# Gated cross-attention with a mixture of experts on eight cores: combine weights turned earlier, expert 5 weighed a pair earlier, the last weight loads placed among broadcasts, x added on VectorE

## Chip, cores and metric

The kernel runs on all 8 NeuronCores of one Trainium2 chip, two of the sixteen batches on each, with the same weights on all of them. The metric is the time of one execution in microseconds on the device, that of the slowest core.

## What is computed

Each of 16 batches has 128 tokens of width 128 and a context of 77 keys. With g a given gate and LN a layer norm without gain:

```
x = x + tanh(g_xattn) * cross_attention(LN(x), ctx)      # 16 heads of 8, RMS norm on q and k, softmax over 77 keys
x = x + tanh(g_ffn) * mixture(LN(x))

mixture(y):
    probs = softmax(y @ Wg + bg)                  # 8 experts, the best 2 are kept, normalised
    out = 0
    for e in range(8):
        h = silu(y @ W1[e] + b1[e]) * (y @ W3[e] + b3[e])   # 512 wide
        out += combine[..., e] * (h @ W2[e] + b2[e])
    return out
```

Every expert is computed for every token; the combine weight of an expert that is not picked is zero.

## The kernel before, in words

A core holds T = 256 tokens (two batches). The first part, to about 29 us, is the attention. The rest, with which the change deals, is the mixture. Each expert's 512 hidden rows are four blocks of 128; two blocks make a pair, so there are 16 pairs, t = 0 to 15, and expert e owns pairs 2e and 2e + 1. For every pair TensorE makes an up half (W1) and a gate half (W3), 128 x 512 each, and later a down product (W2) that adds to the expert's bank `y_ps[e]`. Expert 0 uses plain fp32 matmuls (line 707, one logical matmul is two passes in the trace). For experts 1 to 7 each operand is split into a high and a low part in fp32r, and a product is three matmuls (lines 702, 703, 704): high by high, low by high, high by low.

The engines share a pair thus. ScalarE makes the silu of the up half (line 411), casts the high part of the hidden product (`high`, line 422) and casts the high parts of weights (`split_hi`, line 326), one weight piece to a pair. VectorE makes the hidden product from gate half, bias and silu (`hidden`, line 638), and for the odd pairs and pair 14 the low part (`low`, line 648). GpSimd makes the low part for the other pairs (line 307) and the low parts of weights (line 268). Engines run their own lists in program order and wait for each other by semaphores.

TensorE's list in the mixture is the loop over t at its end: `up_gate(t + 3)`, then `down(t)`. Between them, at t == 1, stand the two transposes that turn the combine weights `cw` (tokens by experts) into `cT_ps` (experts by tokens, line 935). They wait for the last of eleven routing steps on VectorE and for the silu of pair 2, whose up half has the same bank. ScalarE copies the result to `cT` (line 437), in its list behind pair 2's silu and cast and ahead of pair 3's silu. `up_gate(5)` has to wait for pair 3's silu, as both use one bank. At t == 2 TensorE waits for `cT` and adds the b2 term to `acc_ps`; `base_full` says so.

SyncE (SP) issues all large transfers, in the order of its list. First come the inputs, then 24 weight pieces of 256 KB by the list `LOADS` (line 67), each issued once the piece three places ahead of it has landed (`AHEAD`). Behind them: wait for `cT`, store it to `c_rows` in HBM (line 249), wait for that, and read it back as eight broadcasts over all partitions (line 254), one for each expert, each from the third on after the one two before it has landed.

VectorE combines. `weigh(e)` (line 671) multiplies the expert's bank by its broadcast weights, and waits for the down product and the broadcast; `add(e)` (line 680) adds the result to `acc_ps`. Six of these couples follow the hidden product and low part of the pairs listed in `ADDED`; expert 6's stands behind the loop, and expert 7 is weighed in two halves (lines 658, 663). The down product of an expert from 2 on may begin only when the expert two before it was weighed, since they share a bank. The starting value of `acc_ps` is x, written by an identity matmul (line 845), then the attention's projection, then the b2 term; `add(0)` waits for `base_full`. At t == 15 VectorE's list is: low 14, hidden 15, weigh 5, add 5, then expert 6, then expert 7.

Of the kernel before, what the change touches and what calls it, by code (L numbers as in the profile page):

```python
# [8 lines left out]
NB = BATCHES // CORES  # L9
# [8 lines left out]
EXPERTS = 8  # L18
# [14 lines left out]
NCH = 3  # L33
# [30 lines left out]

FIRST_STEPS, STEPS = 6, 3
EARLY_CASTS = 2
LOADS = [(1, 0), (1, 1), (0, 0), (0, 1), (0, 2), (1, 2)] + [(e, k) for e in range(2, EXPERTS) for k in range(NCH)]
AHEAD = 3
ADDED = (6, 7, 9, 11, 13, 15)


def piece(k):
# [13 lines left out]
def build(nc, in_a, in_b, in_g, in_w, c_rows, out):  # L86
# [3 lines left out]
    with ExitStack() as stack:  # L90
# [3 lines left out]
        def sem(name):  # L94
            return stack.enter_context(nc.semaphore(name))
# [107 lines left out]
        up_full, gate_full, silu_done, h_done, hh_done, hl_done, down_done = (  # L203
            sem(n) for n in ("up_full", "gate_full", "silu_done", "h_done", "hh_done", "hl_done", "down_done"))
        y_read, acc_done, out_ready = (sem(n) for n in ("y_read", "acc_done", "out_ready"))
        rows_out = sem("rows_out")
        c_in = [sem(f"c_in{e}") for e in range(EXPERTS)]

        ROUTED = 11
# [25 lines left out]
        @block.sync  # L235
        def _(sp):
            sp.dma_start(a_sb[:, 0:XT_AT], in_a[:, 0:XT_AT]).then_inc(a_in, 16)  # L237
            sp.dma_start(a_sb[:, XT_AT:A_W], in_a[:, XT_AT:A_W]).then_inc(xT_in, 16)  # L238
            sp.dma_start(b_sb[:, :], in_b[:, 0:WP_AT]).then_inc(b_in, 16)  # L239
            for i in range(BLK):  # L240
                sp.dma_start(wp_sb[rows(i), :], in_b[:, WP_AT:B_W].rearrange("(r i d) c -> i r d c", r=ROWG, i=BLK)[i]  # L241
                             ).then_inc(wp_in, 16)
            for n, (e, k) in enumerate(LOADS):
                if n >= AHEAD:
                    ahead_e, ahead_k = LOADS[n - AHEAD]
                    sp.wait_ge(w_in[ahead_e][ahead_k], 16)
                sp.dma_start(w_raw[:, e, piece(k)], in_w[e, :, piece(k)]).then_inc(w_in[e][k], 16)  # L247
            sp.wait_ge(cT_done, 1)
            sp.dma_start(c_rows, cT[:, :]).then_inc(rows_out, 16)
            sp.wait_ge(rows_out, 16)  # L250
            for e in range(EXPERTS):
                if e >= 2:
                    sp.wait_ge(c_in[e - 2], 16)
                sp.dma_start(cbc[:, e, :], c_rows[e:e + 1, :].to_broadcast([P, T])).then_inc(c_in[e], 16)
            sp.wait_ge(out_ready, NB)
            sp.dma_start(out, acc[:, :]).then_inc(out_done, 16)
            sp.wait_ge(out_done, 16)
# [182 lines left out]
        def _(dve):  # L440
# [233 lines left out]
            def add(e):  # L674
                dve.wait_ge(y_read, e + 1)
                if e == 0:
                    dve.wait_ge(base_full, 1)
                else:
                    dve.wait_ge(acc_done, e)
                ve.tensor_tensor(acc_ps if e < EXPERTS - 2 else acc[:, :], acc_ps, yt[:, e % 2, :],  # L680
                                 ALU.add).then_inc(acc_done, 1)

            router_steps(FIRST_STEPS)
            for t in range(PAIRS):
                if t == PAIRS - 1:
                    low(t - 1)
                hidden(t)
                if on_vector(t - 1) and t < PAIRS - 1:
                    low(t - 1)
                if t in ADDED:  # L690
                    weigh(ADDED.index(t))
                    add(ADDED.index(t))

# [5 lines left out]
        def _(pe):  # L699
# [142 lines left out]
                weighted(1, r)  # L842
            attended(0)
            centered(1)
            mm(acc_ps, ident, xT, stop=False, skip_group_check=True)
            attended(1)
            pe.wait_ge(wpg_done, 1)
            for b in range(NB):
                mm(acc_ps[:, cols(b)], wpg[:, :], oT[:, b, :], start=False, stop=False, skip_group_check=True)
            turn_x2(0)  # L850
            warm(WARM["x2"], SPARE)

# [20 lines left out]
            first(1, 0, 1)  # L873
            first(1, 1, 1)

            def up_gate(t):
                e = t // EP
                if t == EP:
# [3 lines left out]
                if t % EP == 0 and e > 0:  # L882
# [2 lines left out]
                        pe.wait_ge(hi1_done, 1)  # L885
                    pe.wait_ge(lo_done[e], 2)
                for m, (dst, full) in enumerate(((up[t], up_full), (gate[t], gate_full))):
                    if m == 0 and t > 2:
                        pe.wait_ge(silu_done, 2 * before(t) + 2)
                    elif m == 1 and on_vector(t - 3):  # L890
                        pe.wait_ge(low_done, (t - 3 - EP) // 2 + 1)
                    elif m == 1 and t > 2:
                        pe.wait_ge(h_done, 2 * (t - 3) + 2)
                    for k in range(2):
                        c = m * FF + (2 * (t % EP) + k) * P
                        ins = three(dst[:, k * T:(k + 1) * T], w_hi[:, slot(e), c:c + P], w_lo[:, slot(e), c:c + P],
                                    x2h[:, :], x2l[:, :])
                    ins.then_inc(full, 1)
# [29 lines left out]
            for t in range(PAIRS):  # L928
                if t + LAG < PAIRS:
                    up_gate(t + LAG)  # L930
                if t == 1:
                    pe.wait_ge(route_step, ROUTED)
                    pe.wait_ge(silu_done, 6)
                    for b in range(NB):
                        ins = nc.tensor.transpose(cT_ps[:, cols(b)], cw[:, b, :], ident)
                    ins.then_inc(cT_full, 1)
                if t == 2:
                    pe.wait_ge(cT_done, 1)
                down(t)
# [65 lines left out]
```

## Time and profile before

| | |
|---|---|
| median of 3 runs | 70.63 us (70.63 to 70.75) |
| the profiled execution | 70.7 us |
| its span on the slowest core (7) | 69.1 us |
| spans of cores 0 to 7 | 69.0, 68.0, 68.8, 68.7, 68.7, 68.5, 68.4, 69.1 us |
| TensorE busy (matmul) | 60.7 us, 88% |
| VectorE, ScalarE, GpSimd busy | 43.0, 45.1, 39.0 us |
| moved by DMA | 8.21 MB, mean 119 GB/s |
| weight pieces | 24 of 256 KB, median 3.9 us from issue to landing |
| broadcasts | 8 of 128 KB, median 3.1 us |

The span is the time from the first to the last instruction of a core; the execution's own time is 1.6 us longer than the longest span. Matmuls overlap, so the time from start to start tells their pace better than their duration does. A duration that stands beside "x2" or "x4" covers that many instructions. A bracket at the end of a timeline row is the idle time of the engine just before it, and what ended it.

### The profile page before, as it was taken

Reading aid. Unit: us, or ns where it says so; the run is one execution under the profiler, and the core shown is the slowest. Engines: PE = TensorE matmul, PEld = TensorE weight load, DVE = VectorE, ACT = ScalarE, POOL = GpSimd, SP = SyncE. Lnnn points to the kernel's source line nnn. Section 1 sums busy time; section 2 is a strip of 40 time slices with the busy share of each in tenths; the row PEclk is TensorE's granted clock in tenths of the full one; section 3 lists DMA queues with packets and bytes.
Section 4 is the critical chain, followed back from the end, with each engine's and each line's share of the span. In section 5 each row is a group of like instructions: output and inputs, shape, how many; then the busy total and the mean of one; then the engine's idle time right before and its main releaser. Section 6 shows DMA issues by size and latency. Waiting matters only on the chain.

```text
span 69.1 us, 1986 instructions; the slowest of 8 cores (68.0 to 69.1 us)
## 1 busy us (share of the span) xinstructions
PE 60.7 (88%) x551; PEld 51.9 (75%) x551; DVE 43.0 (62%) x132; ACT 45.1 (65%) x107; POOL 39.0 (56%) x45
## 2 busy tenths in 40 slices
PE   0799997999999889999997999399999999998910
PEld 0679943246697678999986889299999999997800
DVE  2923697872534642778925767487677786789650
ACT  1648849864590576599959999919888777572000
POOL 4900064700590359967944999999989794700000
PEclk9999999999999999999999999999999999999999
DMA  0763844877878885689971602251415000000002
GB/s 0 173 121 64 284 151 146 235 200 202 204 180 197 237 199 134 159 211 266 158 286 63 160 5 87 69 112 53 142 39 125 5 0 0 0 0 9 0 0 76
DMA packets 5499, 8.21 MB, mean 119 GB/s; under 512 B 744, under 2 KB 2288, under 8 KB 5488
## 3 DMA queue, kind: packets, MB, share of 16 engines
q1 hardware_dynamic: 5344, 8.07, 44.0%
q8 instruction: 5, 0.08, 0.6%
q14 instruction: 6, 0.05, 0.2%
q10 hardware_dynamic: 144, 0.00, 0.1%
HBM read 7.93 MB, written 0.14 MB: 117 GB/s over the span
## 4 chain that ended last, share of the span: by engine, by line
DMA 53%; PE 29%; SPq 8%; DVE 3%; issue 3%; DVEq 0%
DMA w_raw<-in_w 45%; PE bank L702 10%; PE bank L704 9%; PE bank L703 9%; DMA wide<-c_rows 5%; SPq L241 4%; DMA c_rows<-cT 4%; SPq L247 2%; PE bank L707 1%; DVE early L671 1%; DVE wide L638 1%; SPq L239 1%; DVE early L663 1%; SPq L238 1%; SPq L237 1%
## 5 line engine op out<-in xcount | busy, mean ns | idle before, releaser
L268 POOL TENSOR_TENSOR w_lo<-w_raw,w_hi 128x512 fp32r<-128x512 f32 (+1 forms) x21 | 26.0, 1266 | 6.2 <-DVE w_hi L549 4.4
L702 PE MATMUL bank<-x2h,w_hi 128*128 128x256 f32 x56 | 16.1, 288 | 0.5 <-ACT wide L411 0.5
L411 ACT ACTIVATE wide<-bank,b_sb 128x256 f32<-128x256 f32 x32 | 13.4, 471 | 4.7 <-PE bank L704 4.5
L703 PE MATMUL bank<-x2h,w_lo 128*128 128x256 f32 x56 | 15.6, 279 | 0.0
L704 PE MATMUL bank<-x2l,w_hi 128*128 128x256 f32 x56 | 15.6, 279 | 0.0
L702 PEld LDWEIGHTS bank<-x2h,w_hi 128*128 128x128 f32 x56 | 10.6, 188 | 1.2 <-issue 1.2
L326 ACT CAST w_hi<-w_raw 128x512 fp32r<-128x512 f32 (+1 forms) x19 | 11.4, 612 | 0.0
L703 PEld LDWEIGHTS bank<-x2h,w_lo 128*128 128x128 f32 x56 | 10.5, 188 | 0.0
L704 PEld LDWEIGHTS bank<-x2l,w_hi 128*128 128x128 f32 x56 | 10.5, 188 | 0.0
L307 POOL TENSOR_TENSOR hl<-wide,hh 128x512 fp32r<-128x512 f32 (+1 forms) x7 | 7.9, 1141 | 3.8 <-ACT hh L422 3.8
L638 DVE SCALAR_TENSOR_TENSOR wide<-bank,b_sb,wide 128x256 f32<-128x256 f32 x18 | 7.9, 479 | 3.1 <-ACT wide L411 1.8
L702 PE MATMUL bank<-hh,w_hi 128*128 128x256 f32 x26 | 7.6, 292 | 1.4 <-DVE early L671 1.4
L638 DVE SCALAR_TENSOR_TENSOR bank<-bank,b_sb,wide 128x256 f32<-128x256 f32 x14 | 6.2, 487 | 4.1 <-PE bank L704 2.3
L704 PE MATMUL bank<-hl,w_hi 128*128 128x256 f32 x26 | 7.4, 284 | 0.0
L703 PE MATMUL bank<-hh,w_lo 128*128 128x256 f32 x26 | 7.3, 282 | 0.0
L707 PE MATMUL bank<-filler 128*128 128x256 f32 (+1 forms) x12 | 5.2, 589 | 2.2 <-DVE bias_k L458 2.2
L702 PEld LDWEIGHTS bank<-hh,w_hi 128*128 128x128 f32 x26 | 4.9, 190 | 1.9 <-issue 1.8
L364 ACT ACTIVATE wide<-bank 77x512 f32<-77x512 f32 x8 | 4.3, 591 | 2.4 <-PE bank L707 2.4
L707 PEld LDWEIGHTS bank<-filler 128*128 128x128 f32 x12 | 2.9, 259 | 3.5 <-issue 3.1
L648 DVE TENSOR_TENSOR hl<-bank,hh 128x512 fp32r<-128x512 f32 x7 | 4.8, 685 | 0.3 <-ACT hh L422 0.3
L704 PEld LDWEIGHTS bank<-hl,w_hi 128*128 128x128 f32 x26 | 4.9, 189 | 0.0
L703 PEld LDWEIGHTS bank<-hh,w_lo 128*128 128x128 f32 x26 | 4.9, 188 | 0.0
(147 smaller groups left out, 110.2 us busy)
## 6 DMA issues: line engine op xcount, KB each, us to landing
w_raw<-in_w SPq DMA_DIRECT2D x24, 256.0 KB, 3.9
wide<-c_rows SPq DMA_DIRECT2D x8, 128.0 KB, 3.1
a_sb<-in_a SPq DMA_DIRECT2D x1, 270.0 KB, 3.0
a_sb<-in_a SPq DMA_DIRECT2D x1, 128.0 KB, 3.0
out_T<-early SPq DMA_DIRECT2D x1, 128.0 KB, 1.7
b_sb<-in_b SPq DMA_DIRECT2D x1, 116.0 KB, 4.5
wp_sb<-in_b SPq DMA_DIRECT2D x4, 16.0 KB
gates<-in_g ACTq DMA_DIRECT2D x1, 1.0 KB, 3.2
```

The source lines that it names most:

```text
L241: sp.dma_start(wp_sb[rows(i), :], in_b[:, WP_AT:B_W].rearrange("(r i d) c -> i r d c", r=ROWG, i=BLK)[i]).then_inc(wp_in, 16)
L268: nc.gpsimd.tensor_tensor(w_lo[:, slot(e), s], w_raw[:, e, s], w_hi[:, slot(e), s].bitcast(f32), ALU.subtract).then_inc(lo_done[e], 1)
L307: nc.gpsimd.tensor_tensor(hl[:, t % HB, s], hf[:, t % FFB, s], hh[:, t % HB, s].bitcast(f32), ALU.subtract).then_inc(hl_done, units)
L326: nc.scalar.copy(w_hi[:, slot(e), s], w_raw[:, e, s]).then_inc(hi_done[e], 1)
L364: nc.scalar.activation(probs[:, b, r, :], score[b][r][0:KEYS, :], ACT.Exp).then_inc(probs_done, 1)
L411: nc.scalar.activation(hf[:, t % FFB, k * T:(k + 1) * T], up[t][:, k * T:(k + 1) * T], ACT.Silu, bias=b1[:, 2 * t + k:2 * t + k + 1]).then ...
L638: ve.scalar_tensor_tensor(out=gate[t][:, s] if on_vector(t) else hf[:, t % FFB, s], in0=gate[t][:, s], scalar=b3[:, 2 * t + k:2 * t + k + ...
L648: ve.tensor_tensor(hl[:, t % HB, :], gate[t][:, :], hh[:, t % HB, :].bitcast(f32), ALU.subtract).then_inc(low_done, 1)
L702: nc.tensor.matmul(dst, a_hi, b_hi, start=start, stop=False)
L703: nc.tensor.matmul(dst, a_lo, b_hi, start=False, stop=False)
L704: return nc.tensor.matmul(dst, a_hi, b_lo, start=False, stop=stop)
L707: return nc.tensor.matmul(dst, a, b, start=start, stop=stop, **more)
```

## The change

The diff makes four edits. `turn_weights()` moves the two transposes from behind `up_gate(4)` to between the up and the gate half of pair 4. The three weight pieces of expert 7 leave `LOADS` and are issued behind the broadcasts of experts 1, 2 and 3, without a wait of their own. x is no longer written by the identity matmul; VectorE adds it to `acc_ps` after pair 5's hidden product (`add_x`), once `base_full` is there, and `add(0)` waits for that; the first projection matmul now starts the bank. In `ADDED` the last entry is 14 in place of 15, so expert 5 is weighed and added behind low 13 and ahead of low 14 and hidden 15.

```diff
--- before.py
+++ after.py
@@ -64,9 +64,10 @@

 FIRST_STEPS, STEPS = 6, 3
 EARLY_CASTS = 2
-LOADS = [(1, 0), (1, 1), (0, 0), (0, 1), (0, 2), (1, 2)] + [(e, k) for e in range(2, EXPERTS) for k in range(NCH)]
+LOADS = [(1, 0), (1, 1), (0, 0), (0, 1), (0, 2), (1, 2)] + [(e, k) for e in range(2, EXPERTS - 1) for k in range(NCH)]
 AHEAD = 3
-ADDED = (6, 7, 9, 11, 13, 15)
+LAST_LOADS = (1, 2, 3)
+ADDED = (6, 7, 9, 11, 13, 14)


 def piece(k):
@@ -203,7 +204,7 @@
         up_full, gate_full, silu_done, h_done, hh_done, hl_done, down_done = (
             sem(n) for n in ("up_full", "gate_full", "silu_done", "h_done", "hh_done", "hl_done", "down_done"))
         y_read, acc_done, out_ready = (sem(n) for n in ("y_read", "acc_done", "out_ready"))
-        rows_out = sem("rows_out")
+        rows_out, x_added = sem("rows_out"), sem("x_added")
         c_in = [sem(f"c_in{e}") for e in range(EXPERTS)]

         ROUTED = 11
@@ -240,11 +241,14 @@
             for i in range(BLK):
                 sp.dma_start(wp_sb[rows(i), :], in_b[:, WP_AT:B_W].rearrange("(r i d) c -> i r d c", r=ROWG, i=BLK)[i]
                              ).then_inc(wp_in, 16)
+            def load(e, k):
+                sp.dma_start(w_raw[:, e, piece(k)], in_w[e, :, piece(k)]).then_inc(w_in[e][k], 16)
+
             for n, (e, k) in enumerate(LOADS):
                 if n >= AHEAD:
                     ahead_e, ahead_k = LOADS[n - AHEAD]
                     sp.wait_ge(w_in[ahead_e][ahead_k], 16)
-                sp.dma_start(w_raw[:, e, piece(k)], in_w[e, :, piece(k)]).then_inc(w_in[e][k], 16)
+                load(e, k)
             sp.wait_ge(cT_done, 1)
             sp.dma_start(c_rows, cT[:, :]).then_inc(rows_out, 16)
             sp.wait_ge(rows_out, 16)
@@ -252,6 +256,8 @@
                 if e >= 2:
                     sp.wait_ge(c_in[e - 2], 16)
                 sp.dma_start(cbc[:, e, :], c_rows[e:e + 1, :].to_broadcast([P, T])).then_inc(c_in[e], 16)
+                if e in LAST_LOADS:
+                    load(EXPERTS - 1, LAST_LOADS.index(e))
             sp.wait_ge(out_ready, NB)
             sp.dma_start(out, acc[:, :]).then_inc(out_done, 16)
             sp.wait_ge(out_done, 16)
@@ -674,11 +680,15 @@
             def add(e):
                 dve.wait_ge(y_read, e + 1)
                 if e == 0:
-                    dve.wait_ge(base_full, 1)
+                    dve.wait_ge(x_added, 1)
                 else:
                     dve.wait_ge(acc_done, e)
                 ve.tensor_tensor(acc_ps if e < EXPERTS - 2 else acc[:, :], acc_ps, yt[:, e % 2, :],
                                  ALU.add).then_inc(acc_done, 1)
+
+            def add_x():
+                dve.wait_ge(base_full, 1)
+                ve.tensor_tensor(acc_ps, acc_ps, xT, ALU.add).then_inc(x_added, 1)

             router_steps(FIRST_STEPS)
             for t in range(PAIRS):
@@ -687,6 +697,8 @@
                 hidden(t)
                 if on_vector(t - 1) and t < PAIRS - 1:
                     low(t - 1)
+                if t == ADDED[0] - 1:
+                    add_x()
                 if t in ADDED:
                     weigh(ADDED.index(t))
                     add(ADDED.index(t))
@@ -842,11 +854,10 @@
                 weighted(1, r)
             attended(0)
             centered(1)
-            mm(acc_ps, ident, xT, stop=False, skip_group_check=True)
             attended(1)
             pe.wait_ge(wpg_done, 1)
             for b in range(NB):
-                mm(acc_ps[:, cols(b)], wpg[:, :], oT[:, b, :], start=False, stop=False, skip_group_check=True)
+                mm(acc_ps[:, cols(b)], wpg[:, :], oT[:, b, :], start=(b == 0), stop=False, skip_group_check=True)
             turn_x2(0)
             warm(WARM["x2"], SPARE)

@@ -872,6 +883,13 @@
             first(1, 1, 0)
             first(1, 0, 1)
             first(1, 1, 1)
+
+            def turn_weights():
+                pe.wait_ge(route_step, ROUTED)
+                pe.wait_ge(silu_done, 6)
+                for b in range(NB):
+                    ins = nc.tensor.transpose(cT_ps[:, cols(b)], cw[:, b, :], ident)
+                ins.then_inc(cT_full, 1)

             def up_gate(t):
                 e = t // EP
@@ -885,6 +903,8 @@
                         pe.wait_ge(hi1_done, 1)
                     pe.wait_ge(lo_done[e], 2)
                 for m, (dst, full) in enumerate(((up[t], up_full), (gate[t], gate_full))):
+                    if m == 1 and t == EP + 2:
+                        turn_weights()
                     if m == 0 and t > 2:
                         pe.wait_ge(silu_done, 2 * before(t) + 2)
                     elif m == 1 and on_vector(t - 3):
@@ -928,12 +948,6 @@
             for t in range(PAIRS):
                 if t + LAG < PAIRS:
                     up_gate(t + LAG)
-                if t == 1:
-                    pe.wait_ge(route_step, ROUTED)
-                    pe.wait_ge(silu_done, 6)
-                    for b in range(NB):
-                        ins = nc.tensor.transpose(cT_ps[:, cols(b)], cw[:, b, :], ident)
-                    ins.then_inc(cT_full, 1)
                 if t == 2:
                     pe.wait_ge(cT_done, 1)
                 down(t)
```

## Rows read from the trace of the kernel before

**Rows 1.** Span and mean granted TensorE clock, cores 0, 7 and die 0.
```profile
core 0: 69.0 us, clock 1.000
...
core 7: 69.1 us, clock 1.000
die 0 (median of its cores): 68.7 us, clock 0.999
```

**Rows 2.** Chain that ended last, core 7, 20 to 45 us: start, us, what.
```profile
31.67 5.74 DMA w_raw<-in_w
...
37.89 2.54 DMA c_rows<-cT
...
40.49 3.62 DMA wide<-c_rows
```

**Rows 3.** Timeline, core 7: start, us, engine, line, operation, [idle before, releaser].
```profile
44.20 0.42 DVE L671 TENSOR_TENSOR early<-bank,wide 128x256 f32<-128x256 f32 x1 [0.78 <-DMA wide<-c_rows]
...
44.87 0.36 PE L702 MATMUL bank<-hh,w_hi 128*128 128x256 f32 x1 [1.04 <-DVE early L671]
```

**Rows 4.** Timeline, core 0, PE, 33 to 45.5 us.
```profile
33.76 1.02 PE L707 MATMUL bank<-wide,w_raw 128*128 128x256 f32 x4
34.44 0.47 PE L702 MATMUL bank<-x2h,w_hi 128*128 128x256 f32 x1
...
35.33 0.28 PE L702 MATMUL bank<-x2h,w_hi 128*128 128x256 f32 x1
...
36.04 0.38 PE L935 MATMUL bank<-ident_sb,cw 128*8 128x128 f32 x2
36.26 1.03 PE L707 MATMUL bank<-wide,w_raw 128*128 128x256 f32 x4
37.74 0.36 PE L702 MATMUL bank<-x2h,w_hi 128*128 128x256 f32 x1 [0.46 <-ACT wide L411]
...
44.76 0.35 PE L702 MATMUL bank<-hh,w_hi 128*128 128x256 f32 x1 [0.17 <-issue]
```

**Rows 5.** Timeline, core 0, ACT, 33 to 49 us.
```profile
34.27 0.87 ACT L411 ACTIVATE wide<-bank,b_sb 128x256 f32<-128x256 f32 x2
...
36.51 0.36 ACT L437 COPY cT<-bank 8x256 f32<-8x256 f32 x1 [0.86 <-PE bank L935]
36.78 0.81 ACT L411 ACTIVATE wide<-bank,b_sb 128x256 f32<-128x256 f32 x2
```

**Rows 6.** Timeline, core 0, PE and others, 62 to 70 us.
```profile
63.26 0.28 PE L704 MATMUL bank<-hl,w_hi 128*128 128x256 f32 x1
...
63.93 0.36 PE L702 MATMUL bank<-hh,w_hi 128*128 128x256 f32 x1 [0.38 <-DVE early L671]
```

**Rows 7.** Timeline, core 0, DVE, 33 to 49 us.
```profile
42.66 0.88 DVE L638 SCALAR_TENSOR_TENSOR wide<-bank,b_sb,wide 128x256 f32<-128x256 f32 x2 [0.87 <-ACT wide L411]
...
44.09 0.41 DVE L671 TENSOR_TENSOR early<-bank,wide 128x256 f32<-128x256 f32 x1
```

**Rows 8.** Timeline, core 0, POOL, 30 to 52 us.
```profile
43.18 1.31 POOL L307 TENSOR_TENSOR hl<-wide,hh 128x512 fp32r<-128x512 f32 x1
```

**Rows 9.** Timeline, core 0, ACT, 47 to 60 us.
```profile
49.95 0.63 ACT L326 CAST w_hi<-w_raw 128x512 fp32r<-128x512 f32 x1
```

**Rows 10.** Timeline, core 0, PE, 22.5 to 26.5 us.
```profile
23.76 0.68 PE L707 MATMUL bank<-a_sb,ident_sb 128*128 128x256 f32 x2
24.73 0.46 PE L707 MATMUL bank<-wpc,oT 128*128 128x128 f32 x2 [0.29 <-DVE oT L545]
```

**Rows 11.** Timeline, core 0, DVE, 50 to 66 us.
```profile
61.87 0.69 DVE L648 TENSOR_TENSOR hl<-bank,hh 128x512 fp32r<-128x512 f32 x1 [0.26 <-ACT hh L422]
62.48 0.87 DVE L638 SCALAR_TENSOR_TENSOR wide<-bank,b_sb,wide 128x256 f32<-128x256 f32 x2
63.26 0.41 DVE L671 TENSOR_TENSOR early<-bank,wide 128x256 f32<-128x256 f32 x1
63.85 0.43 DVE L680 TENSOR_TENSOR bank<-bank,early 128x256 f32<-128x256 f32 x1 [0.17 <-DVE early L671]
```

## The prediction

> **What bounds the kernel now.** I read the spans of the cores first, then the chain of waits of the slowest one, then the timelines of single engines. Two cores are level at the end, core 7 with 69.1 us and core 0 with 69.0 [rows 1], and they are late for different reasons. So the sum has to be made for both.
>
> On core 7 the chain runs through transfers [rows 2]. The load of the last piece of expert 6 takes 5.74 us and lands at 37.41. Only then does SP get through its list of weight loads and store the combine weights (2.54 us), and expert 0's broadcast takes another 3.62 us. VectorE sits idle for 0.78 us before it can weigh expert 0, and TensorE 1.04 us before the down product of expert 2 that needs the bank [rows 3]. From there TensorE runs without a gap to the last pairs.
>
> Core 0 has no such wait. There TensorE pauses 0.46 us in front of pair 5's up half, and what ends the pause is ScalarE's silu of pair 3 [rows 4]. ScalarE had been free since 35.65 (the cast after silu 2), but its next instruction is the copy of the turned combine weights, which waited 0.86 us for the transposes; silu 3 follows it at 36.78 [rows 5]. From that silu on, ScalarE works in an unbroken row up to the down product at 44.76, so its delay is handed on. The second pause is near the end: 0.38 us before the down product of pair 14, released by the weighing of expert 5 on VectorE [rows 6].
>
> **The turn moved forward (first step).** The two transposes start at 36.04; the six matmuls of pair 4's gate half ahead of them take 36.04 - 35.33 = 0.71 us [rows 4]. The new place is thus 35.33. Their waits: silu 2 ends at 34.27 + 0.87 = 35.14, with 0.15 us from ScalarE's end to TensorE's start (37.59 to 37.74) 35.29, so 0.04 us are spare [rows 4, 5]; the routing steps are done before that silu is. The copy and silu 3 then start 0.71 us earlier, silu 3 ends at 36.88, and pair 5's up half could start at 37.03. TensorE itself pays one more change between kinds of matmul: the first six after the fp32 passes took 35.33 - 34.44 = 0.89 us where six others took 0.71, so 0.18. Pair 1's down passes start at 36.44 instead of 36.26 and fill 34.44 - 33.76 = 0.68 us, to 37.12 [rows 4]. Pair 5 begins at 37.12 instead of 37.74: 0.62 us earlier for TensorE, 0.71 for ScalarE and all that follows it.
>
> Which of the two counts is read at expert 2's down product (44.76). TensorE idled 0.17 us in front of it, so with its 0.62 it is ready at 43.97. VectorE's weighing of expert 0 ends at 44.50 and GpSimd's low part of pair 4 at 44.49 [rows 7, 8]; both hang on ScalarE's row and come 0.71 earlier, which makes 44.50 - 0.71 + 0.26 (the latency of the same rows) = 44.05. I take 0.71; the ends of this term are 0, if the switch or a later wait swallows it, and 0.75.
>
> **The last loads behind two broadcasts (second step).** SP then stands free when the combine weights are copied. On core 0 it already did, and VectorE did not wait for the broadcast there [rows 7]; both ends shift by the same 0.71, so nothing is gained or lost. On core 7 the store goes out at 36.16 at the latest (core 0's time of the copy, 36.87, less 0.71). With the same 2.54 and 3.62 us and 0.1 for issues, expert 0's broadcast has landed by 42.4. VectorE would want it at 44.20 - 0.78 - 0.71 = 42.71. So core 7 gains 1.49 us here and drops behind core 0. The store now goes out behind the piece that lands at 37.41; counted from that landing with the same durations it would be 37.41 + 2.54 + 3.62 = 43.6, which is the other bound [rows 2]: core 7 would then lose 0.9 of the 1.49 and still stand at 68.0, level with core 0. I take 42.4, as a store that was issued 1.3 us ahead of a landing should not need its whole 2.54 behind it. By the Trainium skill (DMA: Bandwidth & Descriptors, section Queues, rings and completion order) descriptors on a DMA engine are consumed in ring order and a completion count lands only after the earlier writes of that engine. That rule makes a rival below.
>
> The loads that moved now compete with broadcasts 2 to 7. Each issue is SP's alone and is hidden in its waits for landings; if it weren't, broadcast 2 and those behind it would slide by the three issues. VectorE wants them a pair or two apart from pair 9 on, and waited for none but the first. Expert 7's first piece is cast by ScalarE at 49.95 [rows 9]; issued after the second broadcast at about 39.5 (36.16 + 2.54 and the issues), with 5.74 us, the longest load in these rows, it lands by 45.3. Nothing lost; if that cover is gone, ScalarE's whole row slides by the lateness.
>
> **x on VectorE (third step).** The identity matmul (0.68 us) leaves TensorE, but it ran while TensorE waited for VectorE's oT: 0.29 us of waiting were left [rows 10]. Gain 0, from the row. The pause grows to 0.29 + 0.68 = 0.97 us at most. The new addition has the size of those that VectorE does anyway (0.41 us for the weighing [rows 7]) and stands behind pair 5's hidden product, in front of a wait of 0.87 us for ScalarE [rows 7]. Cost 0; without that cover 0.41, and weighing 0, the low part of pair 5 and pair 6's product are queued behind it. Expert 0's add now waits for the x add, which precedes it by a whole pair. The first of the two projection matmuls opens the bank in place of the identity matmul, at no cost.
>
> **Expert 5 weighed a pair earlier (fourth step).** Today VectorE does low 14 at 61.87, hidden 15 at 62.48, weighing 5 at 63.26 [rows 11]. Pair 14's down product starts at 63.93; TensorE would be free at 63.26 + 0.12 = 63.38 [rows 6]. Now weighing and add 5 come after low 13, which ends at about 61.61 (0.26 before 61.87). With the durations of weighing 5 and its add, and a start 0.08 before the end of the one ahead as in these rows, they run from 61.53 to 61.53 + 0.41 + 0.17 + 0.43 = 62.54 [rows 11], and low 14 from 62.46 to 63.15, 0.59 late. With the 0.26 of latency the down product starts at 63.41, not 63.93. I take 0.50 us gained. What is late next is low 14 itself, 0.03 to 0.05 us behind TensorE. Hidden 15 ends at 62.48 + 0.59 + 0.87 = 63.94, before pair 15's passes begin (63.43 and six matmuls of 0.12, 64.15). Expert 6's weighing and add (1.01 us more) end at 64.95, before those passes (1.03 us, as in [rows 4]) do at 65.18. Ends: 0 and 0.55 (63.38 itself).
>
> **Sum.** Core 0: 69.0 - 0.71 - 0.50 = 67.8. Core 7: 69.1 - 1.49 - 0.50 = 67.1. The profiled execution took 70.7 for a span of 69.1, so 1.6 lie around it: 67.8 + 1.6 = 69.4. The median of the runs (70.63) is 0.07 lower, which is within the rounding: 69.4.
>
> **Rivals.**
> The fifth pair gives nothing (0.11): the transposes wait, with only 0.04 us spare, or TensorE's switch pushes more than 0.18. For: the thin margin. Against: every term has a row. Core 0 keeps 0.50: 70.1.
> The tail gives nothing (0.10): low 14, now 0.59 us later, becomes the wait that the weighing was. Against: the latency would have to be 0.76 us, not 0.26. Time 69.9.
> The store is still held on a core like 7 (0.05): it goes out while the piece that lands at 37.41 and those ahead of it are under way, and if they hold the store and then the first broadcast up to the old landing at 44.10, core 7 gains 0.50 alone: 68.6 + 1.6 = 70.2. Against: that takes 1.4 us more than the 42.7 at which the broadcast is wanted, with less in the queue than before. This is what the skill's rule of the ring order, above, would have to do.
> Late last weights (0.03): ScalarE waits 1.2 us at the cast of 49.95, and the gain is gone: 70.6. The cast will want the piece at 48.7, so this takes a landing at 49.9, 10 us after issue, where 5.74 is the longest.
> Slower (0.06): TensorE's clock. Its pause before the second attention product grows from 0.29 to as much as 0.97 us. If the clock were then granted at 1.2 GHz, the work from 24.73 to 30 would run at half speed: up to 5.3 us more, 69.4 + 5.3 = 74.7; from 1.4 us on it ends slower than now. For: nothing protects the place. Against: core 7 has a TensorE wait of 1.04 us and a mean clock of 1.000 [rows 1, 3]. The Trainium skill (TensorE: Matmul & The Clock Gate, section What's actually happening) says that the array's clock is throttled by default and released by activity.
>
> **How the numbers follow.** The forecast has 0.65. A measurement can tell about 0.2% (0.14 us) from no change. Faster: 0.65 + 0.11 + 0.10 + 0.05 = 0.91; within 0.2%: the late weights, 0.03; slower: 0.06. The low end: core 0 is the latest of eight and the median of its die stands at 68.7 [rows 1]; with the larger ends of both terms 68.7 - 0.75 - 0.55 + 1.6 = 69.0. The high end takes in the rivals up to 70.2, which leaves 0.09 outside and something for the forecast's own error.
>
> **What would show it.** Right: the cT copy and silu 3 begin 0.7 us earlier on every core; no pause before pair 5's up half beyond 0.1; no DVE wait for a broadcast; the x add in the gap before pair 6's product; low 14 after add 5 and a pause under 0.1 before pair 14's down product; spans near 67.8 with clock 1.000. Wrong: a pause that stays at pair 5 or pair 14, a ScalarE wait on w_raw near 49, or a granted clock below 1 after 24 us.

## The result and the profile after

The changed kernel took 71.19, 71.32, 73.28 and 79.65 us in four executions, a median of **72.3 us**. The kernel before takes 70.69 us (70.63 to 70.81, 4 executions). The ratio is 1.0077, with a 95% interval of 1.0046 to 1.0109: slower by 0.8%, where 69.4 us was forecast. The ratio rests on the two shorter ones, since in the others cores ran at a mean clock of 0.95 and 0.8, so what is to be explained is 71.2; these two have one or two cores at 0.972 to 0.974 too, where the profiled execution before has none below 0.99, so the ratio contains what that clock costs.

The spans say something else at first sight. Seven of eight cores lie between 67.5 and 68.6 us, below the 69.0 and 69.1 of before [rows 1].

```profile
core 0: 68.3 us, clock 1.000
...
core 4: 69.2 us, clock 0.972
...
core 7: 68.6 us, clock 0.995
die 0 (median of its cores): 68.2 us, clock 1.000
```

So three things have to be found: why core 4 is longer than the rest, why the others gained 0.5 us and not 1.3, and why 71.19 - 69.2 = 2.0 us now lie outside the longest span, where 1.6 did.

**The timeline of TensorE on core 0** answers to [rows 4, 6, 10]. The line numbers have moved: 702 to 704 are now 714 to 716, 707 is 719, 935 is 891.

```profile
24.32 0.46 PE L719 MATMUL bank<-wpc,oT 128*128 128x128 f32 x2 [0.83 <-DVE oT L551]
...
34.93 0.38 PE L891 MATMUL bank<-ident_sb,cw 128*8 128x128 f32 x2
...
36.63 0.38 PE L714 MATMUL bank<-x2h,w_hi 128*128 128x256 f32 x1
...
44.00 0.36 PE L714 MATMUL bank<-hh,w_hi 128*128 128x256 f32 x1 [0.52 <-DVE early L677]
...
62.50 0.28 PE L716 MATMUL bank<-hl,w_hi 128*128 128x256 f32 x1
62.62 0.28 PE L714 MATMUL bank<-hh,w_hi 128*128 128x256 f32 x1
```

Cores start their mixture at different times, so I count from the second attention product (24.73 on core 0 before, 24.32 now). The transposes stand at 11.31 before and at 10.61 now: 0.70 earlier. Pair 5's up half has no pause ahead of it any more and starts 0.70 earlier (13.01 to 12.31), not 0.62: the six matmuls of pair 4's gate half take 0.81 us behind the transposes (35.06 to 35.87), where the prediction had 0.89. But the down product of expert 2 stands at 44.76 - 24.73 = 20.03 before and at 44.00 - 24.32 = 19.68 now. Only 0.35 of the 0.70 has got through, and a pause of 0.52, released by the weighing of expert 0, stands in front of it. At the end, pair 14's down product (62.62) follows the matmul ahead of it by 0.12. From the down product of expert 2 to the issue of the output it was 66.98 - 44.76 = 22.22 us and is 65.59 - 44.00 = 21.59. SyncE's rows for that issue on core 0, before and after:

```profile
66.98 0.34 SPq L256 DMA_DIRECT2D out_T<-early  x1
```

```profile
65.59 0.34 SPq L262 DMA_DIRECT2D out_T<-early  x1
```

ScalarE's timeline shows the copy and silu 3 moved as well, 0.70 earlier by the same count (11.78 to 11.08 and 12.05 to 11.35):

```profile
35.40 0.36 ACT L443 COPY cT<-bank 8x256 f32<-8x256 f32 x1 [0.16 <-PE bank L891]
35.67 0.82 ACT L417 ACTIVATE wide<-bank,b_sb 128x256 f32<-128x256 f32 x2
```

**The timeline of VectorE on core 0** has the lost 0.35:

```profile
40.58 0.42 DVE L691 TENSOR_TENSOR bank<-bank,a_sb 128x256 f32<-128x256 f32 x1
41.55 0.88 DVE L644 SCALAR_TENSOR_TENSOR wide<-bank,b_sb,wide 128x256 f32<-128x256 f32 x2 [0.54 <-ACT wide L417]
42.73 0.69 DVE L654 TENSOR_TENSOR hl<-bank,hh 128x512 fp32r<-128x512 f32 x1 [0.30 <-issue]
43.33 0.41 DVE L677 TENSOR_TENSOR early<-bank,wide 128x256 f32<-128x256 f32 x1
...
60.76 0.41 DVE L677 TENSOR_TENSOR early<-bank,wide 128x256 f32<-128x256 f32 x1
61.35 0.43 DVE L686 TENSOR_TENSOR bank<-bank,early 128x256 f32<-128x256 f32 x1 [0.17 <-DVE early L677]
61.69 0.68 DVE L654 TENSOR_TENSOR hl<-bank,hh 128x512 fp32r<-128x512 f32 x1
```

The x add (40.58) lies in the gap in front of pair 6's hidden product, which shrinks from 0.87 to 0.54, as foreseen. But in front of low 5 there is an idle 0.30 us put down to "issue": no other engine is waited for. Low 5 starts 1.18 us after the hidden product ahead of it. Before, low 5 began 0.82 behind that product, with no pause, between the two instructions of [rows 7]:

```profile
43.48 0.69 DVE L648 TENSOR_TENSOR hl<-bank,hh 128x512 fp32r<-128x512 f32 x1
```

**The output.** SyncE's waits for the landed output take 1.4 or 1.6 us in both kernels, and what is behind them differs. On core 5 the span ends 68.5 - 66.25 = 2.25 us after the issue of the output before, of which the wait is 1.6: 0.65 left. Now it is 67.5 - 65.01 = 2.49, wait 1.4: 1.1 left. Core 0 has 0.6 (2.02 - 1.4) and 1.1 (2.71 - 1.6). The DMA table of core 0 tells what else differs. Before, then after:

```profile
q14 instruction: 6, 0.05, 0.2%
```

```profile
q14 instruction: 5, 0.04, 0.2%
```

(Columns: packets, MB, share.) And the wait of core 0 that was taken off above, in the view of waits (us in total, times, longest):

```profile
SPq L263 <- DMA out_T<-early: 1.6, 1, 1.6
```

One packet of 8 KB, a piece of instructions, is no longer fetched within the span. By its record it has moved from 51.6 us to 68.6, after SyncE's last instruction.

**Core 4.** Stretches of time of core 4, then one of the same of core 0. Columns: busy time with the number of instructions of PE, PEld, DVE, ACT and POOL, then the granted clock, the DMA share and GB/s.

```profile
24.00:25.00 1.00, 0.62 (x3) 0.65 (x4) 0.48 (x2) 0.18 (x1) 0.37 (x1) 0.72 0.81 193
25.00:27.00 2.00, 1.88 (x9) 1.62 (x9) 0.55 (x2) 1.23 (x5) 1.30 (x2) 0.50 0.83 242
27.00:28.00 1.00, 1.00 (x7) 1.00 (x7) 0.00 (x0) 0.46 (x1) 1.00 (x2) 0.57 0.73 121
28.00:30.00 2.00, 2.00 (x18) 1.92 (x17) 1.02 (x6) 0.92 (x3) 1.22 (x2) 1.00 0.89 239
```

```profile
25.00:27.00 2.00, 1.66 (x12) 1.18 (x11) 0.69 (x3) 1.57 (x5) 1.61 (x2) 1.00 0.71 193
```

TensorE's timeline on core 4 at the start of it, and the down product of expert 2:

```profile
24.38 0.71 PE L719 MATMUL bank<-wpc,oT 128*128 128x128 f32 x2 [0.83 <-DVE oT L551]
...
45.15 0.35 PE L714 MATMUL bank<-hh,w_hi 128*128 128x256 f32 x1 [0.53 <-DVE early L677]
```

Core 4 is granted half the clock, 1.2 instead of 2.4 GHz, from the end of the pause on (24.4) to 27.9 us. The first two matmuls behind the pause take 0.71 us on it and 0.46 on core 0. Its down product of expert 2 stands 45.15 - 24.38 = 20.77 us behind the second attention product, 1.1 later than on core 0 (19.68). The pause is 0.83 us on five cores and 0.99 on three; core 4, one of the five, is the only one whose clock fell there.

### The profile page after: what moved, and what is told of

Its sections match the earlier page's. It is cut to its first block, busy times and chain, and to the rows that moved or that the text cites. A ratio compares the mean times of both kernels' runs of the same rounds, so it can differ in the third digit from the quotient of the medians.

```text
span 69.2 us, 1981 instructions; the slowest of 8 cores (67.5 to 69.2 us)
## 1 busy us (share of the span) xinstructions
PE 61.7 (89%) x549; PEld 53.6 (77%) x549; DVE 43.2 (62%) x133; ACT 45.3 (65%) x107; POOL 39.0 (56%) x45
## 4 chain that ended last, share of the span: by engine, by line
PE 76%; issue 6%; ACT 6%; DVE 6%; ACTq 0%; DVEq 0%
PE bank L719 40%; PE bank L714 11%; PE bank L716 11%; PE bank L715 11%; ACT wide L417 3%; ACT hh L428 2%; DVE rden L548 1%; DVE wide L644 1%; PE bank L764 1%; DVE filler L459 1%; PE bank L726 1%; DVE early L677 1%; DVE early L669 1%; ACT w_hi L332 1%; PE bank L807 1%
```

## The experiments

The theory after the result was four separate losses, three from the third step and one from the second. TensorE's longer pause costs clock on a core (about 0.6 us of the execution: core 4's 69.2 against the next, 68.6). Two more items in VectorE's list move a fixed pause of that engine into the open (0.36). Three waits fewer in SyncE's list do the same at its end (0.5). And 0.35 us lie outside the span. The main rival: the x add itself, as work on VectorE or as a write to a bank, is the cause of the first, second and fourth.

By "a disturbed core" I mean one whose mean clock is below 0.98 (0.968 to 0.976 mostly). The kernel before has one in 9 of the 51 executions that ran beside these experiments, and takes 71.8 to 71.9 us in eight of the nine (73.4 in the other).

**e1_filler**, the changed kernel with a matmul without use in the place that the identity matmul left:
```diff
             centered(1)
+            hold((2 * P,), bank[3])
             attended(1)
```


> The changed kernel with one filler matmul of the same shape (fp32, 128x256, two passes) where the identity matmul stood; x is still added on VectorE. Clock theory: the pause of 0.83 us ahead of the second attention product lets some core fall to 1.2 GHz; filled, it is 0.3 us as before, no core shows a clock below 1 between 23 and 30 us, the spread between executions goes, and the slowest span is about 68.6 instead of 69.2 (time about 70.6). Schedule theory (the time was lost to later waits alone): the clock goes up but the time stays at 71.2. Both theories leave the SP pause of 0.46 us at the end as it is.

Measured: 70.55 us (12 executions, 70.27 to 71.84), ratio 0.9965 (0.9939 to 0.9992). The pause is as short as before:

```profile
23.90 0.46 PE L719 MATMUL bank<-wpc,oT 128*128 128x128 f32 x2 [0.30 <-DVE oT L551]
```

The eight undisturbed executions lie at 70.27 to 70.6. Four of twelve have a disturbed core; of the changed kernel, four of four had. In the profiled one the clock falls at another place, core 6 at 17.7 us. So the filled pause takes away most of the first loss, 0.6 us, and none of the others: distance 19.68, the end and the 1.9 us outside stay. The spread between executions, which was expected to go, stayed.

**e2_sp_waits**, the changed kernel with the number of items in SyncE's list restored, by waits that were met long ago:
```diff
+            for k in range(3):
+                sp.wait_ge(w_in[EXPERTS - 1][k], 16)
             sp.wait_ge(out_ready, NB)
```


> The changed kernel with three waits added to SP's list ahead of its wait for the result, on semaphores that are long up (the landings of expert 7's pieces); they restore the number of instructions that SP had. Position theory: SP pauses between its items 75 and 76 wherever those fall; with three more items the pause lies in its long wait for the result, the 0.46 us between the landed output and the drain shrink to 0.06, the late 8 KB instruction fetch goes from 68 us to about 50, and the time falls by 0.5 us in the span and 0.4 outside it: 70.3 if the clock falls on a core as it did. Rival: the pause belongs to the end of the program; it stays 0.46 and the time stays 71.2.

Measured: 70.98 us (10 executions), ratio 1.0043 (1.0014 to 1.0072). Core 0 issues its output at 65.53 and ends at 67.5: 2.0 us, less the wait of 1.4 us leaves 0.6, as before. The sixth packet is back:

```profile
65.53 0.34 SPq L264 DMA_DIRECT2D out_T<-early  x1
```

```profile
q14 instruction: 6, 0.05, 0.2%
```

Three waits that wait for nothing take 0.5 us from the end of the span: from the output's issue on it was 2.46 to 2.71 us on the eight cores and is 1.97 to 2.21, of which the wait is 1.4 to 1.6 in both. The 0.4 us that were expected outside the span did not come, 1.9 to 2.0 stay there, so the 70.3 us forecast for this run was missed. The pause of TensorE is long here, and nine of ten executions have a disturbed core (0.974 or 0.975); the profiled one is the tenth, so no trace shows where their clock fell.

**e3_x_on_pe**, the third step alone undone: x by the identity matmul again.
```diff
             centered(1)
+            mm(acc_ps, ident, xT, stop=False, skip_group_check=True)
             attended(1)
...
-                if t == ADDED[0] - 1:
-                    add_x()
```


> The changed kernel with its third step undone: x by the identity matmul, no x add on VectorE. Clock and position theories: the clock stays 1.0 between 23 and 30 us (0.6 us on the slowest core), and VectorE's pause of 0.37 us at its items 186 and 187 falls behind the issue of pair 5's low part again, so the down product of expert 2 starts 0.36 us earlier relative to the second attention product (19.3 us after it instead of 19.7); SP's end pause stays. Time about 70.2. Rival, that the shift of VectorE's low part is contention with ScalarE or PSUM and not its place in the list: 19.7 stays.

Measured: 70.08 us (69.7 to 70.98, 4 executions), ratio 0.9892 (0.982 to 0.9964). The down product of expert 2 is at 43.69 - 24.36 = 19.33; VectorE's pause in front of low 5 is gone; 1.6 us lie outside the span. The 0.5 us of SyncE stay (core 0: 67.8 - 65.28 - 1.4 = 1.1). So VectorE's pause and the time outside hang on this step, and no clock fell behind TensorE's pause, which is short again. But the profiled execution, the longest of the four, has a core whose clock fell without the long pause. Core 5, and core 0 in the same stretch:

```profile
18.00:21.00 3.00, 3.00 (x44) 1.79 (x40) 0.73 (x3) 1.15 (x3) 2.46 (x2) 0.50 0.78 213
```

```profile
18.00:21.00 3.00, 3.00 (x104) 2.64 (x100) 1.12 (x4) 2.22 (x5) 2.52 (x2) 1.00 0.87 242
```

**e4_all_three**, everything of the change kept, x add on VectorE too, with the filler, SyncE's three waits and one more wait in VectorE's list:
```diff
             def add_x():
                 dve.wait_ge(base_full, 1)
+                dve.wait_ge(base_full, 1)
                 ve.tensor_tensor(acc_ps, acc_ps, xT, ALU.add).then_inc(x_added, 1)
```


> The changed kernel with the filler matmul, the three SP waits, and one more wait of VectorE (on a semaphore that is already up) in front of the x add, which moves its item 187 to the wait ahead of the low part. Clock and position theories: all three losses go, 0.6 + 0.85 + 0.3 us: about 69.5. If the losses are not of these three kinds, it stays above 70.5.

Measured: 69.92 us (69.5 to 70.03, 4 executions), ratio 0.9874 (0.9804 to 0.9943), clock 1.000 on all cores of the profiled one. Expert 2's down product is at 43.48 - 24.17 = 19.31. VectorE, core 0:

```profile
40.43 0.42 DVE L694 TENSOR_TENSOR bank<-bank,a_sb 128x256 f32<-128x256 f32 x1
41.39 0.88 DVE L646 SCALAR_TENSOR_TENSOR wide<-bank,b_sb,wide 128x256 f32<-128x256 f32 x2 [0.54 <-ACT wide L419]
42.21 0.69 DVE L656 TENSOR_TENSOR hl<-bank,hh 128x512 fp32r<-128x512 f32 x1
```

The add is there and the pause is not: low 5 starts 0.82 behind the product ahead of it, not 1.18. One wait more than in e1 and the changed kernel made the engine 0.36 us earlier. (The filler and SyncE's waits, which this run has too, left the 19.68 as it was in e1 and e2.) The rival, that the add's work costs this, is out. Counted in the records of the trace, the pause (0.36 to 0.40 us) lies between items 187 and 188 of VectorE's list in both. Before, item 187 was the wait behind low 5, which was then running and hid it. With two items more, item 187 is the wait for `hh`, and the pause stands in front of low 5. With three, item 187 is the second half of the hidden product itself, which runs meanwhile. 1.9 to 2.0 us stay outside the span, which is why this run missed its forecast of 69.5.

**b1_pe_sp**, x on TensorE (as in e3) and SyncE's three waits (as in e2), so steps one, two and four.

> The first, second and fourth step with x still by the identity matmul, and three waits in SP's list on semaphores that are up. It should have none of the three losses found so far: clock as often at 1.0 as the kernel before, the down product of expert 2 at 19.32 us after the second attention product (20.02 before), VectorE's and SP's pauses behind other waits, the drain 0.06 us behind the landed output, 1.6 us outside the span. Summed from the x-on-TensorE run, whose undisturbed executions took 69.7 to 70.3 with SP's 0.5 us pause: 69.2 to 69.8, about 69.4, ratio to the kernel before near 0.981. If the SP pause were worth nothing in the time, it stays at 69.9.

Measured: **69.55 us** (69.32 to 70.53, 6 executions), ratio 0.982 (0.9789 to 0.9851), the fastest version that ran more than once. Two of the six have a disturbed core (0.975) and take 70.53.

```profile
core 0: 67.6 us, clock 1.000
...
core 2: 67.8 us, clock 1.000
...
die 0 (median of its cores): 67.4 us, clock 1.000
```

Expert 2's down product is at 19.29 to 19.34 on seven cores. On core 0 it is at 19.56: VectorE waits 0.15 us there for expert 0's broadcast. Without VectorE's own pause in front of it, the broadcast is only just in time.

```profile
43.11 0.42 DVE L679 TENSOR_TENSOR early<-bank,wide 128x256 f32<-128x256 f32 x1 [0.15 <-DMA wide<-c_rows]
```

**b2_old_sem**, e4 with no new semaphore: the x add raises `row_done`, which add 0 waits for at 2.
```diff
-                ve.tensor_tensor(acc_ps, acc_ps, xT, ALU.add).then_inc(x_added, 1)
+                ve.tensor_tensor(acc_ps, acc_ps, xT, ALU.add).then_inc(row_done, 1)
```


> The kernel with x on VectorE and all three mendings, but the x add signals by a semaphore that is there already (row_done, from 1 to 2), so the program has as many semaphores as before. The kernels with x on VectorE all have 1.9 to 2.0 us outside the longest span, those with x on TensorE 1.6. Semaphore theory: one more semaphore costs 0.35 us at the start or end; here it is 1.6 and the time about 69.55. Length theory: it is VectorE's two or three more instructions; here it stays 1.9 and 69.9.

**b3_one_more_sem**, b1 with one more semaphore, raised by an early memset.
```diff
-            ve.memset(eps_w[:, :], RMS_EPS / D)
+            ve.memset(eps_w[:, :], RMS_EPS / D).then_inc(spare_done, 1)
```


> The x-on-TensorE kernel with three SP waits, and one more semaphore that an early memset of VectorE raises and nobody waits for. Semaphore theory: 1.9 to 2.0 us outside the longest span. Length theory: 1.6.

Measured: b2 69.81 us (5 executions), ratio 0.9861 (0.9833 to 0.989), 1.92 to 2.01 us outside; b3 69.53 us (one execution), 1.63 outside. The number of semaphores isn't the cause of the time outside the span.

**b4_longer_list**, b1 with three more waits in VectorE's list, all met long before, no arithmetic.
```diff
+                if t == ADDED[0] - 1:
+                    for _ in range(3):
+                        dve.wait_ge(base_full, 1)
                 if t in ADDED:
```


> The best version so far (x on TensorE, three SyncE waits) with three more waits in VectorE's list ahead of pair 5's own work, all long released, so its list is as long as in the version with all three additions; no arithmetic is added. The time of a run less its longest span is 1.6 us where x is on TensorE and 1.9 to 2.0 where it is on VectorE. If the length of VectorE's list sets this: 1.9 to 2.0 here. If it is the add itself, or TensorE's one matmul less: 1.6.

**b5_spare_add**, b1 with two more waits and an addition whose result is overwritten.
```diff
+                if t == ADDED[0] - 1:
+                    for _ in range(2):
+                        dve.wait_ge(base_full, 1)
+                    ve.tensor_tensor(yt[:, 1, :], acc_ps, xT, ALU.add)
                 if t in ADDED:
```


> The best version so far with two more waits and one spare VectorE addition ahead of pair 5's own work (the accumulation bank plus x into a buffer that is overwritten later), x itself still added on TensorE. If an addition on VectorE of that bank, or one more item of its list with arithmetic, is what lengthens the time outside the span: 1.9 to 2.0. If it is that TensorE no longer issues the x matmul: 1.6. In both cases the span should stay within 0.4 us of 67.7.

Measured, one execution each: b4 69.43 us for a longest span of 67.5, so 1.93 outside; b5 70.11 for 68.1, so 2.01. Both have x on TensorE. The length of VectorE's list is enough to bring the 0.35; neither the add nor the missing matmul is needed. Over all executions, the seven kernels with a VectorE list as long as before have 1.50 to 1.67 us outside the longest span, and the seven with two or three items more 1.83 to 2.03.

**s_turn**, **s_added** and **s_loads**, the kernel before with one step alone: the first, the fourth (`ADDED = (6, 7, 9, 11, 13, 14)`), the second (`LOADS` without expert 7 and its three pieces behind the broadcasts of experts 1 to 3).

> The kernel before with its first step alone, the transposes between the halves of pair 4. Position theory: VectorE's list is unchanged, so its pause of 0.37 us stays behind pair 5's low part, and the whole 0.70 us arrive: the down product of expert 2 comes 19.32 us after the second attention product on cores whose first broadcast is in time, where 20.02 stood. On cores like core 7 the broadcast decides and less arrives. The tail keeps its 0.38 us pause. Ratio to the kernel before 0.990 to 0.994. Rival, that a turned order costs TensorE as much as it brings ScalarE: 20.02 stays and the ratio is 1.

> The kernel before with the fourth step alone (expert 5 weighed after pair 14's hidden step). Theory: the stretch from expert 2's down product to the output's issue shortens by 0.6 us, as in the changed kernel, and nothing else moves: ratio 0.990 to 0.993. Rival: the tail gains only where the middle was also quicker: ratio 0.998 to 1.002.

> The kernel before with the second step alone (the last weight loads moved among the combine weight loads, which takes three waits out of SyncE's list). Theory: SyncE's pause falls behind the landed output, 0.46 us instead of 0.06 and a drain of 0.1 instead of 0.01, against a broadcast that arrives up to 0.1 us earlier: ratio 1.003 to 1.008. Rival, that the pause belongs to the changed kernel as a whole: the gap stays at 0.06 and the ratio within 0.998 to 1.002.

| | median (executions) | ratio (95%) |
|---|---|---|
| s_turn | 70.68 us (6) | 0.9953 (0.9897 to 1.0009) |
| s_added | 70.22 us (10) | 0.9939 (0.9909 to 0.9968) |
| s_loads | 71.21 us (10) | 1.0034 (0.9996 to 1.0072) |

s_added has 65.77 - 44.17 = 21.60 us from the down product of expert 2 to the output's issue on core 0, as the changed kernel does, and 20.02 ahead of it, as the kernel before. The tail's gain is independent of the rest.

s_turn has the gain of the first step on the cores whose first broadcast is in time (19.32 on five), and loses it on others, as core 2 shows on VectorE:

```profile
42.77 0.69 DVE L648 TENSOR_TENSOR hl<-bank,hh 128x512 fp32r<-128x512 f32 x1
45.05 0.42 DVE L671 TENSOR_TENSOR early<-bank,wide 128x256 f32<-128x256 f32 x1 [1.59 <-DMA wide<-c_rows]
```

So the second step is what the first one needs: an earlier turn asks for an earlier broadcast, and SyncE has to be free for it. The interval of the time holds 1, so the rows carry this and not the time; three of the six executions have a disturbed core.

s_loads has no such wait above 0.1 us on any core, and SyncE's pause at the end (core 0: 68.8 - 66.07 - 1.6 = 1.1; five packets on q14 on all cores). So the second step by itself pays 0.5 us for the three waits that it removes and gets only the broadcasts for it. The interval of its time still holds 1.000; the rows of the end are clearer than the time. Four of ten executions have a disturbed core; why stays open.

## Why the prediction was wrong

**First step, right.** 0.71 was taken, 0.70 came, on ScalarE as on TensorE. The margin of 0.04 us was enough. At expert 2's down product the whole of it shows in e3 and e4 (20.03 to 19.33 and 19.31); in the changed kernel the third step takes half of it back.

**Second step, half right.** The broadcast came in time on every core, as computed, and s_turn shows that without this step it is late on three of eight. The margin is thin (b1, core 0). What failed is "Nothing lost". I counted the issues that are moved and looked at the three loads; their three waits left SyncE's list too (21 waits for landings became 18), and I took that to be free. It moved SyncE's pause from a wait of 17 us, where it was hidden, to the end of the span: +0.5.

**Third step, "Gain 0", "Cost 0": the step that failed most.** The cover for the add's 0.41 us was there and did cover it. Three other things followed. The list of VectorE got two items longer, which brought its pause out in front of low 5: +0.36. It added 0.35 outside the span. And the pause of TensorE grew from 0.29 to 0.83 or 0.99, and on core 4 the clock fell right behind it: about +0.6 of the execution. The clock rival was given 0.06 and named this place; its price of up to 5.3 us was too high, for the fall ended at 27.9 and cost the core 1.1. The argument against it, a pause of 1.04 us on core 7 with clock 1.000, came from a place at 44 us; it didn't carry over to 24 us. The Trainium skill (TensorE: Matmul & The Clock Gate, section What's actually happening) has the clock throttled by default and released by activity. Core 4 agrees as far as it goes, its fall came right behind the pause; seven cores with a pause as long or longer kept 2.4 GHz, and the fall at 17.7 us in e3 came while TensorE was busy.

**Fourth step, right, larger than taken.** 0.50 was taken, 0.63 came. The pause went to nothing, so the upper end of 0.55 was reached, and the first matmul behind a pause costs 0.19 us to the next start (63.93 to 64.12 before) where others cost 0.12: 0.07 more that had no term.

**The sum again, with what was measured.** Forecast 69.4; less 0.13 for the tail; plus 0.36, 0.5 and 0.35 gives 70.5; plus 0.6 for core 4 gives 71.1, against 71.19 and 71.32. With what these edits brought along taken out again the forecast's own sum nearly stands: b1, with steps one, two and four, has 69.32 to 69.60 in its undisturbed executions, where 69.4 less the 0.13 is 69.3.

**What was shown and what wasn't.** Shown by an experiment that changes nothing else: SyncE's 0.5 (e2 against the changed kernel), the 0.35 outside (b4 against b1, though b4 ran once), the tail (s_added). VectorE's 0.36 is shown by e4 against e1 and e2 taken together, as e4 has the additions of both besides its own.

For the pause and the clock the evidence is a count and one trace. Disturbed cores stand in 13 of 14 executions with the long pause (the changed kernel and e2), in 5 of 21 with the same x add and the short one (4 of 12 in e1, 0 of 4 in e4, 1 of 5 in b2), and in 25 of all 111 with the short pause. The spans make this stronger, since they tell the two places of the fall apart. In the four traces with the fall at 17.7 us (e1, b2, e3, s_turn) the disturbed core starts its second attention product at 26.02 to 26.04. From there e1 takes 19.68 us to expert 2's down product, 21.6 to the output's issue and 2.5 to the end, so by this estimate such a core has a span of 69.8; its five disturbed cores have 69.8 to 70.0. In the kernel before the same sum gives 70.3 (26.03 + 20.03 + 22.2 + 2.0), and the eleven disturbed cores of its eight executions at 71.8 to 71.9 us have 70.2 to 70.4. The changed kernel differs from e1 by the filler alone, and the six disturbed cores of its three shorter executions that lie below 70 have 69.2 to 69.5, not 69.8 (a seventh has 71.3). In e2 the estimate would be 69.3 (26.03 + 19.68 + 21.6 + 2.0), and eight of the nine executions have a disturbed core at 68.7 to 69.1. So a fall that does not fit 17.7 us is there in 11 of the 14 executions with the long pause, and the disturbed cores of the kernel before and of e1 all fit it, but for one execution at 73.4 us. Why the clock falls on one core and not on seven others with the same pause stays open, and so does the place at 17.7 us.

That the place of the pauses follows the number of items is shown. That they are waits for instructions is argued: for SyncE from the packet, which is inside the span in every kernel whose pause is hidden and behind it in every other, but starts at 68.6 us, after the pause (67.5 to 68.0); for VectorE from the fixed item number alone. The Trainium skill (Runtime: NRT & Kernel Launch, section Instruction fetch mechanics) says that the sequencer fetches the next block of instructions through its own DMA queue and that crossing a block boundary is mostly hidden. That fits the kernel before, where one pause lay behind a running instruction and the other in a wait; in the changed kernel, where neither is hidden, they cost 0.36 and 0.46 us. Why a longer list of VectorE adds time outside the span is open.

## What to carry to other kernels

In these kernels the lists of VectorE and SyncE pause at item numbers that stay the same when the list grows. A change that adds or removes instructions, even waits that never wait, shifts such a pause along the work; look where it lands (an idle time put down to "issue", an end of the span that grew after the output had landed), and push it back into a long wait, or behind a running instruction, with spare waits. And an operation that only fills time on TensorE may still be worth its place: before it is moved away, ask what the engine does instead.

When edits need each other (here the earlier turn and the freed queue), time them together and alone; a total near nothing can be six terms of 0.35 to 0.7 us of both signs.

## What the runs showed that was not expected

- SyncE's list of this kernel pauses for 0.46 us in one place; three more waits move the place and make the whole kernel 0.5 us shorter (e2).
- VectorE's pauses for 0.36 to 0.40 us between items 187 and 188, whatever these are.
- About 0.35 us of execution time outside all spans come and go with two or three items in VectorE's list (1.6 to 1.93 in b4, where they do nothing).
- The granted clock fell to 1.2 GHz from 24.4 to 27.9 us behind a pause of 0.83 us (1.1 us lost on core 4), and in other executions from 17.7 to 21.1 us with TensorE busy at that time. That one is the dearer: on core 5 of e3 the second attention product starts at 26.03, on the other seven at 24.12 to 24.55.
